# Moving one load ahead of a store on SyncE's queue, and two subtractions of GpSimd from behind the first group to behind the third

## The chip, the cores and the metric

The kernel runs on one core of a Trainium2 chip. The metric is the device time of one execution in microseconds (us), lower is better. The core has TensorE (PE, matmuls), VectorE (DVE), ScalarE (ACT), GpSimd (POOL) and SyncE (SP). Here SP issues all DMA transfers, one after the other from one queue, and stands still at each semaphore it has to wait for.

## The reference, cut to what matters

A block of a graph network with a masked softmax over 4096 nodes, followed by a feed-forward network of eight experts:

```python
x_bar = jnp.mean(x, axis=0, keepdims=True)            # x is normalised by its rows first
lQ, lK, lV = masked_x @ Wlq, x @ Wlk, x @ Wlv + blv
local_scores = jnp.where(adj_matrix, lQ @ lK.T * scale, -1e9)
max_score = max(rowmax(local_scores), global_scores, es)
le = jnp.exp(local_scores - max_score)
res = le / denom @ lV + ge / denom * gV + ee / denom * eV
x = x + jnp.maximum(res, masked_x)
...
x = x + ffn(layernorm(x))
```

Products are made in pieces: a value is split into a high part (rounded by a copy on ACT) and a low part (the value minus the high part, a subtraction on DVE or POOL), and three matmuls add high x high, high x low and low x high.

## The kernel before

The 4096 queries come in eight blocks of 512. For each block the kernel goes through 32 tiles of 128 keys: PE makes a tile of scores (`score(t)`), DVE adds the mask (`mask(t)`, L900, which reads PSUM and the tile `bias`) and keeps the running maximum (`keep(t)`, L909 for the second tile of a block, L921 for the others). ACT makes exponentials later, and PE weighs the values with them. Tile numbers t run through all blocks.

The first block is special, because the keys aren't there yet. They come in eight groups g of 512 rows of `x`, and everything that prepares group g runs beside the scores of the group before it. Names of this stage, in the order of work on a group:

- SP: `load_x(g)` (`xg`, two buffers), DVE: moments of the rows (`st`, `mv`), POOL: reciprocal deviation (`veps`, `rstd`, L764 and L766), DVE: shift (`nmr`, L1155), ACT: normalised rows (`lnf`, L1464, two buffers called even and odd).
- PE turns them (L1778), ACT and DVE split the turned rows into `lnT_hi` and `lnT_lo`.
- ACT makes the high part of the values (`vst`, L1471) and POOL the low part in two halves (`vst`, L778). SP stores `vst` to DRAM (`v_scratch`, L589 before, L592 after).
- POOL makes `bias` from the adjacency bytes (`bias_of(t)`, L703). There are two `bias` buffers, so `bias_of(t)` waits for `mask(t - 2)`.

Step g of the loop on DVE masks the tiles 4g - 4 to 4g - 1, on POOL it makes `bias` of tiles 4g - 2 to 4g + 1.

Inside this stage lie two other jobs. One prepares the queries of the second block: SP loads its masked rows (`load_masked(sp, 1)`, two transfers into `mg_raw`, L247), ACT copies the high part (`mg_hi`, L1314), POOL and DVE each subtract one half of the low part (`mg_lo`, L772 on POOL in step 1, L1162 on DVE in step 1, between the masks of tiles 2 and 3), and PE makes the queries in step 3. The other splits four weight matrices: ACT copies `w_high`, POOL subtracts `w_low` (`low_weight_matrix(n)`, L794). They are stored to DRAM in step 4 and used much later. In step 1 POOL also has `centred_values` (L786, L789).

The order of work on each engine is the order in which it is written. Semaphores alone order the engines among each other: `vlo_ready` counts halves of low values, `q_done` counts query products, `bias_ready` counts `bias` tiles.

Of the kernel before, what the change touches and what calls it, by code (L numbers as in the profile page):

```python
# [57 lines left out]
def gnn_moe_kernel(nc, x, mx, mxT, adj, wlqT, wlkT, wgkT, wgqT, wgv, bgv, wes, wlv, blv, wev, bev,  # L58
# [15 lines left out]
    with ctx:  # L74
# [25 lines left out]
        def sem(name):  # L100
            return ctx.enter_context(nc.semaphore(name))
# [13 lines left out]
        def kblocks(ap):  # L115
            return ap.rearrange("(k p) n -> p k n", p=P)
# [98 lines left out]
        def masked_parts(n):  # L215
            return (mg_raw, mg_hi, mg_lo) if n < 2 else (m_raw, m_hi, m_lo)
# [11 lines left out]
        mhi_ready, mlo_ready, mlo_0_ready, q_done = (sem(n) for n in ("mhi_ready", "mlo_ready", "mlo_0_ready", "q_done"))  # L228
# [14 lines left out]
        def load_masked(sp, n):  # L243
            raw, _, _ = masked_parts(n)
            for m in range(2):
                row = m * (N // 2) + n * RUN
                sp.dma_start(raw[:, :, m * RUN:(m + 1) * RUN], mxT[:, row:row + RUN].rearrange("(k p) q -> p k q", p=P)).then_inc(m_loaded, 16)  # L247

        def load_adjacency(sp, g):
            sp.dma_start(adj8[:, g % 2], adj[g // (KT // 4), g % (KT // 4)]).then_inc(adj_in[g % 2], 16)  # L250
# [203 lines left out]
        with nc.Block() as block:  # L454
            @block.sync
            def _(sp):
# [113 lines left out]
                def load_x(g):  # L570
                    sp.dma_start(xg[:, g % 2], x[g * CH:(g + 1) * CH].rearrange("(t p) d -> p t d", p=P)).then_inc(x_in[g % 2], 16)

                def group(g):
                    if g == 0:
                        sp.wait_ge(qw_done, 1)
                        for n, w in enumerate((wgkT, wgqT)):
                            sp.dma_start(wq_in[:, n], kblocks(w)).then_inc(wg_loaded, 16)
                        sp.wait_ge(ln_ready, 1)
                        load_x(2)
                        for n, w in enumerate((wlv, wev, attn_wT, next_wT)):  # L580
                            sp.dma_start(w_all[:, n], kblocks(w)).then_inc(w_loaded, 16)
                        sp.dma_start(wlv0_b[:, :], wlv[0].partition_broadcast(P)).then_inc(wlv_loaded, 16)
                        sp.dma_start(blv_row[:, :], blv[None, :]).then_inc(wlv_loaded, 16)
                    if 0 < g < NG - 2:
                        sp.wait_ge(ln_ready, g + 1)
                        load_x(g + 2)
                    if g > 0:
                        sp.wait_ge(vlo_ready, 2 * g)
                        sp.dma_start(v_dram[(g - 1) * TG:g * TG].rearrange("t p c -> p t c"),  # L589
                                     vst[:, (g - 1) % 2].bitcast(fp32)).then_inc(v_stored[(g - 1) % 2], 16)  # L590
                    if g == 1:
                        sp.wait_ge(q_done, 2)  # L592
                        load_masked(sp, 1)
                    if 0 < g < NG:
                        sp.wait_ge(bias_ready, 4 * g)
                        load_adjacency(sp, g + 1)
                    if g == 4:
                        sp.wait_ge(wlo_ready, 4)
                        sp.dma_start(whi_dram, w_high[:, :, :, :].bitcast(fp32)).then_inc(w_stored, 16)
                        sp.dma_start(wlo_dram, w_low[:, :, :, :].bitcast(fp32)).then_inc(w_stored, 16)  # L600
                    if g == 5:
                        sp.dma_start(wes_b[:, :], wes.partition_broadcast(P)).then_inc(wes_loaded, 16)
                        sp.wait_ge(q_done, 4)
                        for m in range(2):
                            sp.dma_start(mx0[:, 2 * m:2 * m + 2],
                                         mx[m * (N // 2):m * (N // 2) + RUN].rearrange("(t p) d -> p t d", p=P)).then_inc(mx0_loaded, 16)
                        sp.dma_start(wgv_in[:, :, :], kblocks(wgv)).then_inc(wg_loaded, 16)
                        for dst, row in ((gv_b, bgv), (bev_b, bev)):
                            sp.dma_start(dst[:, :], row.partition_broadcast(P)).then_inc(rows_loaded, 16)
# [11 lines left out]
                for g in range(NG + 1):  # L621
                    group(g)
# [74 lines left out]
            def _(pool):  # L697
                def bias_of(t):
                    if t % 4 == 0:
                        g = t // 4  # L700
                        pool.wait_ge(adj_in[g % 2], 16 * (g // 2) + 16)
                    wait(pool, masked, t - 1)
                    nc.gpsimd.tensor_scalar(bias[:, t % 2], adj8[:, t // 4 % 2, t % 4 * CH:(t % 4 + 1) * CH], -MASKED, MASKED,  # L703
                                            ALU.mult, ALU.add).then_inc(bias_ready, 1)
# [56 lines left out]
                def reciprocal_deviation(g):  # L761

                    pool.wait_ge(mv_ready, 4 * g + 4)
                    nc.gpsimd.tensor_scalar(veps[:, :], mv[:, g % 2, :, 1], EPS, 0.0, ALU.add, ALU.add).then_inc(veps_ready, 1)  # L764
                    pool.wait_ge(veps_ready, g + 1)
                    nc.gpsimd.tensor_tensor(out=rstd[:, g % 2, :], in0=veps[:, :], in1=mhalf[:, :], op=ALU.pow).then_inc(rstd_ready, 1)  # L766

                def low_queries_input(n, k):

                    raw, high, low = masked_parts(n)  # L770
                    pool.wait_ge(mhi_ready, n + 1)
                    nc.gpsimd.tensor_tensor(out=low[:, k], in0=raw[:, k], in1=high[:, k].bitcast(fp32),  # L772
                                            op=ALU.subtract).then_inc((mlo_0_ready, mlo_ready)[k], 1)

                def low_values(g, h):
                    tiles = slice(2 * h, 2 * h + 2)
                    pool.wait_ge(vhi_ready, g + 1)
                    nc.gpsimd.tensor_tensor(out=vst[:, g % 2, tiles, D:2 * D], in0=lnf[g % 2][:, tiles], in1=vst[:, g % 2, tiles, 0:D].bitcast(fp32),  # L778
                                            op=ALU.subtract).then_inc(vlo_ready, 1)

                def centred_values():

                    pool.wait_ge(w_loaded, 64)
                    pool.wait_ge(wlv_loaded, 32)
                    for k in range(KD):
                        nc.gpsimd.tensor_tensor(out=w_all[:, WLV, k], in0=w_all[:, WLV, k], in1=wlv0_b[:, :],  # L786
                                                op=ALU.subtract).then_inc(wlv_ready, 1)
                    pool.wait_ge(wlv_ready, 2)
                    nc.gpsimd.tensor_copy(w_all[0:1, WLV, 0, :], blv_row[:, :]).then_inc(wlv_ready, 1)  # L789

                def low_weight_matrix(n):
                    pool.wait_ge(whi_ready, n + 1)
                    w = (WEV, WNEXT, WLV, WATT)[n]
                    nc.gpsimd.tensor_tensor(out=w_low[:, w], in0=w_all[:, w], in1=w_high[:, w].bitcast(fp32),  # L794
                                            op=ALU.subtract).then_inc(wlo_ready, 1)
# [17 lines left out]
                for g in range(NG + 1):  # L813
                    t = 4 * g - 4
                    if g > 0:
                        bias_of(t + 2)
                    if g < NG:
                        low_values(g, 0)
                    if g > 0:
                        bias_of(t + 3)  # L820
                    if g < NG:
                        low_values(g, 1)
                    if g > 0:
                        bias_of(t + 4)
                    if 0 < g and g + 2 < NG:
                        reciprocal_deviation(g + 2)
                    if 0 < g < NG:
                        bias_of(t + 5)
                    if g == 0:
                        low_weight_matrix(0)  # L830
                        low_weight_matrix(1)
                    if g == 1:
                        low_queries_input(1, 0)
                        centred_values()
                    if g == 3:
                        low_weight_matrix(2)
                        low_weight_matrix(3)
# [1056 lines left out]
```

## Time and profile before

| what | us |
|---|---|
| median of 3 runs | 1091.56 |
| lowest and highest run | 1089.53, 1094.78 |
| the profiled execution, its own time | 1090.77 |
| its span in the profile | 1089.0 |

The profile is of one execution. Its span runs from the first to the last instruction that the profiler saw; 1.77 us of the execution's own time lie outside it. In the span PE is busy for 95%, DVE for 79%, POOL for 65% and ACT for 50%. The chain of work that ended last lies 82% on PE, 6% on DVE, 4% on POOL and 3% on transfers. The granted clock of TensorE reads 9 tenths or more in all 40 slices. The first exponentials of the first block start at 105.15 us; ahead of them lies the stage that the change touches.

### The profile page before, as it was taken

The page shows a single profiled execution, that of the slowest core. Times are in us where ns is not written, and L with a number is a line of the kernel's source. Part 1 is how long each engine was busy: PE and PEld are TensorE (multiplying, and loading weights), DVE is VectorE, ACT ScalarE, POOL GpSimd, SP SyncE. Part 2 cuts the span into 40 slices and gives each one's busy share as a digit, 9 for nine tenths or more (in the row PEclk, how much of TensorE's full clock was granted, in tenths as well). Part 3 has the DMA queues.
Part 4 walks back from the last instruction along what each step waited for, and adds up shares of the span by engine and source line. Part 5 has one row for each costly group of instructions (what it writes and reads, how often), then busy time and mean ns, then how long its engine had stood idle before and what let it go on. Part 6 is the DMA issues. An engine that isn't in the chain of part 4 may idle for free.

```text
span 1089.0 us, 15804 instructions
## 1 busy us (share of the span) xinstructions
PE 1038.3 (95%) x4996; PEld 866.9 (80%) x4996; DVE 861.0 (79%) x1531; ACT 542.5 (50%) x974; POOL 706.0 (65%) x717
## 2 busy tenths in 40 slices
PE   6868999999999999999999999998898999999998
PEld 5656888887887888788788788886687888898886
DVE  6889887897898789789879978987977775677653
ACT  5540444444444345344444444547457555655664
POOL 5764776777778678676767767768475455554451
PEclk9999999999999999999999999999999999999999
DMA  7585443553354345345325435449846547654621
GB/s 227 190 284 175 128 148 103 165 170 102 124 186 137 116 165 169 103 158 176 121 98 175 163 110 169 144 145 336 291 141 213 210 146 246 215 183 150 209 78 59
DMA packets 104341, 180.39 MB, mean 166 GB/s; under 512 B 14265, under 2 KB 45882, under 8 KB 104002
## 3 DMA queue, kind: packets, MB, share of 16 engines
q1 hardware_dynamic: 104258, 179.38, 48.8%
q8 instruction: 40, 0.66, 0.3%
q14 instruction: 43, 0.35, 0.1%
HBM read 143.63 MB, written 27.33 MB: 157 GB/s over the span
## 4 chain that ended last, share of the span: by engine, by line
PE 82%; DVE 6%; POOL 4%; DMA 3%; issue 3%; ACT 1%; SPq 0%; DVEq 0%; POOLq 0%; ACTq 0%
PE u_ps L1568 18%; PE s_ps L52 11%; PE s_ps L54 11%; PE s_ps L53 11%; PE u_ps L1575 9%; PE u_ps L52 3%; PE u_ps L53 2%; PE u_ps L54 2%; PE mt_ps L52 2%; PE mt_ps L53 2%; PE mt_ps L54 2%; POOL p_lo L711 2%; POOL m_lo L772 1%; PE mb_ps L52 1%; PE mb_ps L53 1%
## 5 line engine op out<-in xcount | busy, mean ns | idle before, releaser
L711 POOL TENSOR_TENSOR p_lo<-p_all,p_hi 128x512 fp32r<-128x512 f32 x224 | 295.4, 1319 | 172.3 <-PE u_ps L1575 104.9
L1299 ACT ACTIVATE p_hi<-scores 128x512 fp32r<-128x512 f32 x224 | 141.7, 632 | 360.4 <-DVE scores L884 360.1
L900 DVE TENSOR_TENSOR scores<-s_ps,bias 128x512 f32<-128x512 f32 x256 | 175.6, 686 | 85.2 <-PE s_ps L54 81.8
L1568 PE MATMUL u_ps<-p_hi,v_in 128*128 128x512 f32 x896 | 241.0, 391 | 0.0
L52 PE MATMUL s_ps<-q_hi,lnT_hi 128*128 128x512 f32 x512 | 201.6, 394 | 11.5 <-DVE scores L900 10.1
L54 PE MATMUL s_ps<-q_hi,lnT_lo 128*128 128x512 f32 x512 | 199.6, 390 | 0.0
L53 PE MATMUL s_ps<-q_lo,lnT_hi 128*128 128x512 f32 x512 | 199.5, 390 | 0.0
L1568 PEld LDWEIGHTS u_ps<-p_hi,v_in 128*128 128x128 f32 x896 | 167.2, 188 | 33.9
L703 POOL TENSOR_SCALAR bias<-adj 128x512 f32<-128x512 uint8 x256 | 164.2, 642 | 15.6 <-DVE scores L900 15.6
L884 DVE TENSOR_TENSOR scores<-scores,mb_ps 128x512 f32<-128x512 f32 x256 | 171.6, 677 | 0.8 <-PE mb_ps L1593 0.8
L921 DVE TENSOR_TENSOR kept_ps<-kept_ps,scores 128x512 f32<-128x512 f32 x232 | 162.2, 699 | 8.0
L1575 PE MATMUL u_ps<-p_lo,v_in 128*128 128x512 f32 x448 | 138.1, 390 | 0.2 <-POOL p_lo L711 0.2
L1305 ACT ACTIVATE p_all<-scores 128x512 f32<-128x512 f32 x224 | 138.0, 616 | 0.0
L733 POOL TENSOR_TENSOR e_lo<-raw,e_hi 128x512 fp32r<-128x512 f32 x64 | 84.0, 1315 | 71.8 <-ACT e_hi L1338 71.8
L52 PEld LDWEIGHTS s_ps<-q_hi,lnT_hi 128*128 128x128 f32 x512 | 96.2, 188 | 34.7 <-DVE scores L900 13.2
L54 PEld LDWEIGHTS s_ps<-q_hi,lnT_lo 128*128 128x128 f32 x512 | 96.2, 188 | 20.2
L53 PEld LDWEIGHTS s_ps<-q_lo,lnT_hi 128*128 128x128 f32 x512 | 96.2, 188 | 19.3
L1575 PEld LDWEIGHTS u_ps<-p_lo,v_in 128*128 128x128 f32 x448 | 84.1, 188 | 18.1 <-POOL p_lo L711 0.6
L52 PE MATMUL u_ps<-h_hi,e_hi 128*128 128x512 f32 x128 | 50.2, 392 | 0.8 <-DVE h_lo L983 0.7
L53 PE MATMUL u_ps<-h_lo,e_hi 128*128 128x512 f32 x128 | 49.9, 390 | 0.0
L54 PE MATMUL u_ps<-h_hi,e_lo 128*128 128x512 f32 x128 | 49.9, 390 | 0.0
L983 DVE TENSOR_TENSOR h_lo<-mb_ps,h_hi 128x512 fp32r<-128x512 f32 x32 | 22.1, 690 | 30.2 <-ACT h_hi L1338 30.2
(214 smaller groups left out, 1776.0 us busy)
## 6 DMA issues: line engine op xcount, KB each, us to landing
v_in<-v_scratch SPq DMA_DIRECT2D x118, 512.0 KB, 3.6
adj<-in_adj SPq DMA_DIRECT2D x64, 256.0 KB, 4.0
raw<-in_wffn SPq DMA_DIRECT2D x32, 512.0 KB, 4.9
v_scratch<-vst SPq DMA_DIRECT2D x8, 1024.0 KB, 6.3
mx<-in_mx SPq DMA_DIRECT2D x18, 256.0 KB, 6.7
xg<-in_x SPq DMA_DIRECT2D x8, 512.0 KB, 4.9
uhi_scratch<-uT_high SPq DMA_DIRECT2D x8, 512.0 KB, 2.7
ulo_scratch<-uT_low SPq DMA_DIRECT2D x8, 512.0 KB, 3.6
```

The lines of the kernel that those rows point to most:

```text
L52: nc.tensor.matmul(out, l_hi, r_hi, start=start and k == 0, stop=False)
L53: nc.tensor.matmul(out, l_hi, r_lo, start=False, stop=False)
L54: last = nc.tensor.matmul(out, l_lo, r_hi, start=False, stop=stop and k == n - 1)
L703: nc.gpsimd.tensor_scalar(bias[:, t % 2], adj8[:, t // 4 % 2, t % 4 * CH:(t % 4 + 1) * CH], -MASKED, MASKED, ALU.mult, ALU.add).then_inc(b ...
L711: nc.gpsimd.tensor_tensor(out=low_part(y), in0=whole_part(y), in1=high_part(y).bitcast(fp32), op=ALU.subtract).then_inc(plo_ready, 1)
L884: nc.vector.tensor_tensor(scores[:, y % SLOTS], scores[:, y % SLOTS], mb_ps[:, :], ALU.subtract).then_inc(centred, 1)
L900: nc.vector.tensor_tensor(scores[:, t % SLOTS], s_ps[t % 3][:, :], bias[:, t % 2], ALU.add).then_inc(masked, 1)
L921: nc.vector.tensor_tensor(top_keys[:, :] if k == LASTS else kept_ps[:, :], kept_ps[:, :], scores[:, t % SLOTS], ALU.max).then_inc(kept, 1)
L1299: nc.scalar.activation(high_part(y), scores[:, y % SLOTS], ACT.Exp, scale=SCALE).then_inc(phi_ready, 1)
L1305: nc.scalar.activation(whole_part(y), scores[:, y % SLOTS], ACT.Exp, scale=SCALE).then_inc(pall_ready, 1)
L1568: nc.tensor.matmul(u_ps[d][:, :], values[:, x % 2, at:at + P], high_part(x), start=k == 0 and part == 0, stop=False)
L1575: last = nc.tensor.matmul(u_ps[d][:, :], values[:, x % 2, d * P:(d + 1) * P], low_part(x), start=False, stop=k == LASTS)
```

## The change

Two pieces of code move, and nothing is added or taken away:

```diff
                     if 0 < g < NG - 2:
                         sp.wait_ge(ln_ready, g + 1)
                         load_x(g + 2)
+                    if g == 1:
+                        sp.wait_ge(q_done, 2)
+                        load_masked(sp, 1)
                     if g > 0:
                         sp.wait_ge(vlo_ready, 2 * g)
                         sp.dma_start(v_dram[(g - 1) * TG:g * TG].rearrange("t p c -> p t c"),
                                      vst[:, (g - 1) % 2].bitcast(fp32)).then_inc(v_stored[(g - 1) % 2], 16)
-                    if g == 1:
-                        sp.wait_ge(q_done, 2)
-                        load_masked(sp, 1)
                     if 0 < g < NG:
                         sp.wait_ge(bias_ready, 4 * g)
                         load_adjacency(sp, g + 1)
...
                     if 0 < g < NG:
                         bias_of(t + 5)
-                    if g == 0:
+                    if g == 2:
                         low_weight_matrix(0)
                         low_weight_matrix(1)
                     if g == 1:
```

The first hunk is SP's queue in step 1. Before the change, from the load of two small rows in step 0 to the loads of step 2:

```order
L582 DMA wlv_b<-in_wlv 128x256
L583 DMA blv_row<-in_blv 1x256
L571 DMA xg<-in_x 128x4x256
L589 DMA v_scratch<-vst 128x4x512
L247 DMA mg_raw<-in_mxT 128x2x256 x2
L250 DMA adj_54<-in_adj 128x2048
```

The same place after the change:

```order
L582 DMA wlv_b<-in_wlv 128x256
L583 DMA blv_row<-in_blv 1x256
L571 DMA xg<-in_x 128x4x256
L247 DMA mg_raw<-in_mxT 128x2x256 x2
L592 DMA v_scratch<-vst 128x4x512
L250 DMA adj_54<-in_adj 128x2048
```

The two transfers into `mg_raw` stand in front of the store of the first group's values, and so in front of its wait for `vlo_ready`.

The second hunk is POOL's order. This is the piece of the difference at the end of step 0 and the start of step 1 (a minus is a row that is gone):

```order
 L766 TENSOR_TENSOR rstd<-veps,mhalf 128x4
 L778 TENSOR_TENSOR vst<-lnf_even,vst 128x2x256 x2
-L794 TENSOR_TENSOR w_low<-w_all,w_high 128x512 x2
 L703 TENSOR_SCALAR bias<-adj_54 128x512
 L778 TENSOR_TENSOR vst<-lnf_odd,vst 128x2x256
```

The two subtractions no longer stand between the low values of the first group and the `bias` of tile 2. This is the piece at the end of step 2 and the start of step 3, where the first `bias` is that of tile 9 and the next that of tile 10:

```order
 L764 TENSOR_SCALAR veps<-mv 128x4
 L766 TENSOR_TENSOR rstd<-veps,mhalf 128x4
-L703 TENSOR_SCALAR bias<-adj_54 128x512 x2
+L703 TENSOR_SCALAR bias<-adj_54 128x512
+L794 TENSOR_TENSOR w_low<-w_all,w_high 128x512 x2
+L703 TENSOR_SCALAR bias<-adj_54 128x512
 L778 TENSOR_TENSOR vst<-lnf_odd,vst 128x2x256
```

They now stand between the `bias` of tile 9 and that of tile 10, ahead of the low values of the fourth group. The other engines' orders are the same in both kernels.

## Rows read from the trace of the kernel before

**Rows 1.** Busy time of each engine by stretch, us from the span's start

```profile
core 0: us, PE busy (x) PEld busy (x) DVE busy (x) ACT busy (x) POOL busy (x), PEclk, DMA share, GB/s
31.00:35.00 4.00, 0.97 (x4) 0.67 (x4) 2.10 (x5) 2.21 (x5) 2.26 (x5) 1.00 0.70 214
...
105.00:1089.00 984.00, 959.69 (x4644) 805.64 (x4642) 777.03 (x1337) 499.34 (x886) 640.67 (x628) 1.00 0.47 159
```

**Rows 2.** Chain that ended last, 16 to 110 us: start us, us, what

```profile
23.90 0.38 SPq L589
...
24.87 6.88 DMA mg_raw<-in_mxT
31.78 1.06 ACT mg_hi L1314
```

**Rows 3.** Timeline of DVE: start us, us, what, [idle before <-releaser]

```profile
24.49 1.18 DVE L909 TENSOR_TENSOR kept_ps<-scores 128x512 f32<-128x512 f32 x1
25.58 1.39 DVE L1147 BATCH_NORM_STATS2 st<-xg 128x6 f32<-128x256 f32 x4
...
32.87 0.69 DVE L1162 TENSOR_TENSOR mg_lo<-mg_raw,mg_hi 128x512 fp32r<-128x512 f32 x1 [3.93 <-ACT mg_hi L1314]
...
34.87 0.68 DVE L900 TENSOR_TENSOR scores<-s_ps,bias 128x512 f32<-128x512 f32 x1
...
39.28 1.39 DVE L1147 BATCH_NORM_STATS2 st<-xg 128x6 f32<-128x256 f32 x4
...
43.81 0.69 DVE L900 TENSOR_TENSOR scores<-s_ps,bias 128x512 f32<-128x512 f32 x1
```

**Rows 4.** Timeline of SP's queue: issues into the DMA queue

```profile
19.49 0.39 SPq L571 DMA_DIRECT2D xg<-in_x  x1
...
29.86 1.17 SPq L571 DMA_DIRECT2D xg<-in_x  x1
```

**Rows 5.** Us from issue to landing, of the issues at 19.49, 24.87 and 29.86

```profile
xg<-in_x SPq DMA_DIRECT2D x1, 512.0 KB, 3.8
...
mg_raw<-in_mxT SPq DMA_DIRECT2D x1, 256.0 KB, 6.9
...
xg<-in_x SPq DMA_DIRECT2D x1, 512.0 KB, 5.4
```

**Rows 6.** Busy time by stretch of 1 us, for the DMA columns

```profile
19.00:20.00 1.00, 1.00 (x6) 0.80 (x5) 0.95 (x7) 1.00 (x2) 0.00 (x0) 1.00 0.11 38
...
23.00:24.00 1.00, 1.00 (x9) 0.90 (x7) 1.00 (x3) 0.05 (x2) 1.00 (x2) 1.00 0.00 0
```

**Rows 7.** Timeline of POOL

```profile
23.83 2.99 POOL L794 TENSOR_TENSOR w_low<-w_all,w_high 128x512 fp32r<-128x512 f32 x2
...
27.58 1.28 POOL L778 TENSOR_TENSOR vst<-lnf_odd,vst 128x512 fp32r<-128x512 f32 x1 [0.17 <-ACT vst L1471]
28.83 0.62 POOL L703 TENSOR_SCALAR bias<-adj 128x512 f32<-128x512 uint8 x1
...
34.24 0.62 POOL L703 TENSOR_SCALAR bias<-adj 128x512 f32<-128x512 uint8 x1 [1.65 <-DVE scores L900]
...
39.98 1.30 POOL L778 TENSOR_TENSOR vst<-lnf_even,vst 128x512 fp32r<-128x512 f32 x1 [1.43 <-ACT vst L1471]
...
43.09 0.62 POOL L703 TENSOR_SCALAR bias<-adj 128x512 f32<-128x512 uint8 x1
...
45.01 1.20 POOL L703 TENSOR_SCALAR bias<-adj 128x512 f32<-128x512 uint8 x2
48.78 1.29 POOL L778 TENSOR_TENSOR vst<-lnf_odd,vst 128x512 fp32r<-128x512 f32 x1 [2.57 <-ACT vst L1471]
```

**Rows 8.** Timeline of ACT

```profile
26.45 1.05 ACT L1471 ACTIVATE vst<-lnf_odd 128x1024 fp32r<-128x1024 f32 x1
```

**Rows 9.** One line or tile, whole run: duration ns min/median/max, first and last start

```profile
L909 DVE TENSOR_TENSOR kept_ps<-scores x8: 699/701/1175, 24.5 to 647.3; 128x512 f32<-128x512 f32 x8
...
L794 POOL TENSOR_TENSOR w_low<-w_all,w_high x4: 1277/1284/1762, 23.8 to 55.6; 128x512 fp32r<-128x512 f32 x4
```

## The prediction

> **What bounds the kernel now.** I began with the busy time by stretch. From 105 us to the end PE is busy for 959.69 of 984.00 us and sets the pace [rows 1]; the change moves nothing there. What it can win or lose lies ahead of that, in the stage in which the keys arrive. There the stretch from 31 to 35 us stands out: PE is busy for 0.97 of 4.00 us, and DVE for 2.10 [rows 1]. The granted clock is 1.00 in all these stretches [rows 1], so the clock plays no part.
>
> The chain that ended last says what the hole waits for: SP's store at 23.90, behind it the load into `mg_raw` issued at 24.87, which takes 6.88 us, then ACT's copy `mg_hi` at 31.78 [rows 2]. On DVE the same hole is the 3.93 us ahead of `mg_lo` at 32.87 [rows 3]. DVE works in order, so the masks of tiles 3 and 4 stand behind `mg_lo`, and PE waits for their score buffers. So 3.93 us of DVE is the most that the load can give back at this place.
>
> POOL is the second thing to read, since it runs through the same stage and hands a `bias` to each mask. It idles twice behind that hole: 1.65 us at 34.24, waiting for a mask, and 1.43 us at 39.98, waiting for ACT's `vst` [rows 7].
>
> **The load, moved.** Ahead of it in SP's new order stands only the load of `x` issued at 19.49 [rows 4]; its own wait, for the first query products, is over by then, since PE has begun to score with them. So it goes out at about 19.9 us, some 4.4 us earlier than before (its second transfer went out at 24.87 [rows 2] and now does at 20.4). The queue is nearly empty: the DMA share is 0.11 from 19 to 20 us, and 0.00 from 23 to 24, when the load of `x` has landed in 3.8 us [rows 5, 6]. Before, the load lay behind a 1 MB store and took 6.9 us [rows 5]. Now 0.5 MB of `x` and 0.5 MB of masked rows follow each other. From the 3.8 us of `x` as the lower end and the 6.9 us as the upper, the second transfer, issued at about 20.4, lands between 24.2 and 27.3 us. ACT gets to it at 27.4 to 27.5, after `vst` (26.45 plus 1.05) [rows 8]. Even the late end is in time, and the load leaves the chain. The store that it passes comes out at most a transfer later; nobody needs it until ACT writes that buffer again, for the third group.
>
> **What is late next.** `mg_hi` then ends at about 28.5 on ACT (it takes 1.06 [rows 2]) and DVE, through with the second `keep` by 28.9 at the latest, goes straight on. But the next mask, of tile 3, needs its `bias`, and POOL makes that at 28.83, behind a half of `vst` that starts at 27.58 because ACT's `vst` ends at 27.5 [rows 7, 8]. Nothing in the change moves that ACT instruction. So POOL becomes the bound. From 28.83 to the end of the `bias` of tile 8 (43.09 plus 0.62, 43.71) it needs 14.88 us, of which 1.65 and 1.43 are idle [rows 7]; the work is 11.80 us. With both idles gone that `bias` ends at 40.63, which is **3.08 us** earlier. They do go: the mask of tile 3 is done by about 31, POOL wants it at 32.6; ACT's `vst` follows the shifted DVE, about 0.6 us ahead of POOL.
>
> DVE is close behind. From the mask of tile 4 to that of tile 8 it needs 8.94 us (34.87 to 43.81 [rows 3]); it can start at about 31.35, when POOL has made that `bias`, and is ready at 40.3, 0.3 us ahead of POOL. The next load of `x` lands at about 35.3 (29.86 plus 5.4 [rows 4, 5]); DVE wants it at 35.8 (39.28 less 3.5 [rows 3]), half a microsecond of cover. If that is gone, the first 0.3 us cost nothing.
>
> **A collision.** At 28.6 DVE's `mg_lo` meets POOL in the middle of a `vst` half; before, POOL stood idle at that moment. What that costs is seen at 24.49: `keep` of the first block, which reads two tiles in SBUF, took 1.18 us where the seven others of its form took 0.70, beside POOL's first `w_low` [rows 3, 9]; and one of the `w_low` took 1.76 in place of 1.28 [rows 9]. So DVE waited for POOL's instruction to end, and then POOL's next one for most of DVE's. I expect the same at `mg_lo`: it waits for 28.86, takes 0.69 [rows 3], and the `bias` of tile 3 behind it comes 0.6 us late. Nothing excludes that POOL gets in first (0 us on POOL, and `mg_lo` loses 0.6 on DVE instead, which has only 0.3 to spare); I take **0.6 us off**, the end nearer to the row at 24.49. The Trainium skill ("SBUF — State Buffer", Who interferes with whom) states it so: a VectorE instruction with two inputs in SBUF and a GpSimd instruction that reads SBUF exclude each other for the whole instruction, and who comes first decides. The trace agrees, with 1.18 against 0.70 us. By that page the sum is 2.5 us, without it 3.1.
>
> **The two subtractions, moved.** At their old place they ended at 26.8 (23.83 plus 2.99 [rows 7]), and POOL then did one `bias` and idled for 0.17 us before `vst` at 27.58 [rows 7]. So taking them away lets nothing on POOL start earlier than 27.58 but the `bias` of tile 2, which DVE doesn't want before 27.0. It frees DVE's `keep` at 24.49 of 0.48 us, which ends in the wait for the `bias` of tile 3. Their gain by themselves is nothing.
>
> At the new place there is a hole. Behind the two `bias` at 45.01 POOL idles for 2.57 us until ACT's `vst` of the fourth group [rows 7]; both ends of that hole hang on the same `rstd` of POOL, so it stays as long when all moves forward. The pair takes twice 1.284, 2.57 us, where nothing interferes [rows 9], and 2.99 at most [rows 7]. So it just fits, or is 0.42 us too long; DVE runs only instructions with an input from PSUM or with one input there, but for the shift `nmr`, which comes during the `bias` ahead of it. I take **0** and keep 0.42 for the range. The `bias` of tile 10, now behind the pair, comes when `vst` would start and has about a microsecond before DVE gets to it.
>
> **Sum.** 3.08 less 0.6 less 0 is 2.5 us. Behind tile 8 every wait of the stage is between engines that all moved by the same amount, so the shift passes to 105 us and from there to the end. The profiled execution took 1090.77 and would take 1088.3; it lies 0.8 below the median of the runs, so the median goes from 1091.56 to **1089.1**.
>
> **The rivals.**
>
> *Full gain.* `mg_lo` costs POOL nothing and POOL's idles go whole, or DVE's idle is what counts: 3.1 to 3.9 us, 1087.7 to 1088.5. For it: it's the size of the hole. Against it: the `bias` at 28.83 can't start earlier, and the row at 24.49. Chance 0.25.
>
> *The load is no earlier in effect.* It crowds the load of `x`, so that DVE's moments at 25.58 start late by what `mg_lo` wins, or it lands after 31 anyway: 0 us, 1091.6. Against it: an `x` landed in 3.8 us, 23.3, leaves 2.3 us of cover [rows 3, 5], and the queue is first in, first out as far as the trace shows. Chance 0.08.
>
> *The pair takes back more than the load gives*, the side on which the kernel gets slower. Its place is POOL between the `bias` of tiles 9 and 10. If ACT's `vst` comes sooner after the `bias` than now, there is no hole, and `vst`, the next `bias` tiles, SP's loads behind them and the masks are late by the whole pair, 2.57 to 2.99 us, and by another 0.6 for `nmr` if it meets the pair: 3.2 to 3.6 against 2.5, 1.1 us slower at the worst, 1092.7. It decides from a hole under 0.1 us on. Against it: the hole of 2.57 [rows 7]. Chance 0.07.
>
> **How the numbers follow.** The forecast, a gain of 2.0 to 2.6 us, has 0.55; 0.05 is left for what I don't see. About 0.5% (5.5 us) can be told from no change here. The three runs of before lie 5.3 us apart, so a median of three moves by some 2 us, an estimate from that spread. The gain of 2.5 has to grow by 3 us to count as faster: 0.08 of the forecast, 0.25 of the full gain and half of the unseen, 0.13 in all. Slower by 5.5 us takes something that no row shows: 0.04. The rest, 0.83, is within 0.5%. The range goes from the full gain less the spread of the runs, 1085.5, to no gain and a little of that spread, 1092.2.
>
> **What the changed profile shows.** If I'm right, the issue into `mg_raw` stands at about 19.9 us, ACT's `mg_hi` at 27.5 with no wait for a transfer, and DVE's `mg_lo` at 28.6, longer than 0.69. POOL runs from 28.8 to 43 without a gap of a microsecond. The mask of tile 8 starts near 41.3 and the first exponential at 102.6, in place of 43.81 and 105.15. `w_low` lies at about 43 and POOL's wait for ACT behind it is nearly gone. I'm wrong if `mg_hi` still waits for a transfer, if DVE's moments wait for `x`, or if the shift at tile 8 has changed by the first exponential.

## The result, and the profile after

The changed kernel takes 1088.68 us (median of 20 runs, 1086.37 to 1090.42), the kernel before 1090.53 in the same comparison (20 runs, 1086.99 to 1094.78). The ratio is 0.9983, with a 95% interval of 0.9975 to 0.9990: 1.85 us less. In two later comparisons the same code gave 0.9968 (0.9956 to 0.9979) and 0.9980 (0.9970 to 0.9991). The profiled execution took 1087.54 us, with a span of 1085.8.

SP's queue after the change, in the columns of [rows 4]:

```profile
18.13 0.39 SPq L571 DMA_DIRECT2D xg<-in_x  x1
18.57 1.01 SPq L247 DMA_DIRECT2D mg_raw<-in_mxT  x2
22.68 0.37 SPq L592 DMA_DIRECT2D v_scratch<-vst  x1
```

The two transfers stand ahead of the store. They landed 4.6 and 5.4 us after their issue, where the second took 6.9 before [rows 5]. The load of `x` ahead of them took 5.0 us where it took 3.8 [rows 5]; it landed at about 23.1, some 0.75 us ahead of DVE's moments, which start at 23.88 below without a wait. This execution began faster: the mask of tile 0 starts at 18.75 us, where it started at 19.98 before. So times are best read from there.

ACT after, to be read beside [rows 8] and the copy in [rows 2]:

```profile
25.23 1.05 ACT L1471 ACTIVATE vst<-lnf_odd 128x1024 fp32r<-128x1024 f32 x1
26.18 1.04 ACT L1314 ACTIVATE mg_hi<-mg_raw 128x1024 fp32r<-128x1024 f32 x1
```

The copy follows `vst` with no wait. DVE after, the rows that answer to [rows 3]:

```profile
23.27 0.70 DVE L909 TENSOR_TENSOR kept_ps<-scores 128x512 f32<-128x512 f32 x1
23.88 1.40 DVE L1147 BATCH_NORM_STATS2 st<-xg 128x6 f32<-128x256 f32 x4
...
27.25 0.95 DVE L1162 TENSOR_TENSOR mg_lo<-mg_raw,mg_hi 128x512 fp32r<-128x512 f32 x1 [0.25 <-ACT mg_hi L1314]
28.78 0.69 DVE L900 TENSOR_TENSOR scores<-s_ps,bias 128x512 f32<-128x512 f32 x1 [0.58 <-POOL bias L703]
...
30.64 0.69 DVE L900 TENSOR_TENSOR scores<-s_ps,bias 128x512 f32<-128x512 f32 x1 [0.37 <-POOL bias L703]
...
39.92 0.69 DVE L900 TENSOR_TENSOR scores<-s_ps,bias 128x512 f32<-128x512 f32 x1 [0.43 <-POOL bias L703]
```

The wait ahead of `mg_lo` fell from 3.93 to 0.25 us, and in its place DVE waits three times for POOL: at tiles 3, 4 and 8, for 0.37 to 0.58 us. POOL after, beside [rows 7]:

```profile
26.36 1.29 POOL L778 TENSOR_TENSOR vst<-lnf_odd,vst 128x512 fp32r<-128x512 f32 x1 [3.12 <-ACT vst L1471]
27.61 1.07 POOL L703 TENSOR_SCALAR bias<-adj 128x512 f32<-128x512 uint8 x1
...
31.83 0.62 POOL L703 TENSOR_SCALAR bias<-adj 128x512 f32<-128x512 uint8 x1
...
36.08 1.29 POOL L778 TENSOR_TENSOR vst<-lnf_even,vst 128x512 fp32r<-128x512 f32 x1
...
41.70 2.56 POOL L794 TENSOR_TENSOR w_low<-w_all,w_high 128x512 fp32r<-128x512 f32 x2
44.22 0.62 POOL L703 TENSOR_SCALAR bias<-adj 128x512 f32<-128x512 uint8 x1
44.89 1.29 POOL L778 TENSOR_TENSOR vst<-lnf_odd,vst 128x512 fp32r<-128x512 f32 x1
```

Behind the row at 26.36 no row of POOL shows a wait until 63.13 us; those of 1.65, 1.43 and 2.57 us are gone. The chain that ended last has changed engines with it: where it ran over the store, the transfer and ACT's copy [rows 2], it now runs over POOL, the pair included, and then meets the next transfer:

```profile
26.36 1.29 POOL vst L778
27.65 1.02 POOL bias L703
...
41.74 2.52 POOL w_low L794 x2
...
56.92 8.83 DMA xg<-in_x
65.77 1.41 DVE st L1147 x4
```

The following table has the stage by kernel in us, from the starts of DVE's masks and of the first exponential on ACT, one profile each. From the mask of tile 8 to that of tile 16, where the pair's new place lies, all 13 profiles take 18.55 to 18.61 us, with the pair there or without it.

| kernel | tile 0 to 8 | tile 16 to 20 | tile 28 to 32 | tile 0 to first exponential | ratio to before (95% interval) |
|---|---|---|---|---|---|
| before | 23.83 | 11.27 | 8.51 | 85.17 | 1 |
| changed | 21.17 | 11.61 | 10.05 | 84.39 | 0.9983 (0.9975 to 0.9990) |
| changed, second profile | 21.14 | 11.24 | 8.52 | 82.46 | 0.9968 (0.9956 to 0.9979) |
| changed, third profile | 21.15 | 11.18 | 10.06 | 83.95 | 0.9980 (0.9970 to 0.9991) |
| load alone | 21.12 | 11.57 | 10.05 | 84.31 | 0.9982 (0.9971 to 0.9994) |
| pair alone | 24.07 | 11.22 | 8.51 | 85.35 | 1.0006 (0.9993 to 1.0019) |
| one input in SBUF | 20.69 | 11.17 | 8.51 | 81.60 | 0.9963 (0.9951 to 0.9975) |
| pair in step 1 | 23.57 | 11.15 | 8.51 | 84.79 | 1.0000 (0.9987 to 1.0012) |
| DVE's half later | 22.19 | 11.12 | 10.07 | 84.89 | 0.9984 (0.9969 to 1.0000) |
| score first | 21.15 | 11.29 | 8.51 | 82.52 | 0.9968 (0.9953 to 0.9983) |
| load of x first | 21.16 | 8.44 | 8.52 | 80.05 | 0.9958 (0.9943 to 0.9973) |
| load of x first, again | 21.16 | 8.44 | 10.07 | 81.60 | 0.9953 (0.9936 to 0.9971) |
| load of x and score first | 21.15 | 8.45 | 8.51 | 80.03 | 0.9938 (0.9921 to 0.9955) |

### The profile page after: what moved, and what is told of

Its sections match the earlier page's. It is cut to its first block, busy times and chain, and to the rows that moved or that the text cites. A ratio compares the mean times of both kernels' runs of the same rounds, so it can differ in the third digit from the quotient of the medians.

```text
span 1085.8 us, 15804 instructions
## 1 busy us (share of the span) xinstructions
PE 1039.4 (96%) x4996; PEld 866.9 (80%) x4996; DVE 860.4 (79%) x1531; ACT 542.6 (50%) x974; POOL 706.3 (65%) x717
## 4 chain that ended last, share of the span: by engine, by line
PE 79%; DVE 6%; POOL 6%; DMA 3%; issue 3%; ACT 2%; SPq 1%; DVEq 0%; POOLq 0%; ACTq 0%
PE u_ps L1568 18%; PE s_ps L52 11%; PE s_ps L54 11%; PE s_ps L53 11%; PE u_ps L1575 9%; PE u_ps L52 2%; PE u_ps L54 2%; PE u_ps L53 2%; PE mt_ps L52 2%; PE mt_ps L53 2%; PE mt_ps L54 2%; POOL p_lo L711 2%; POOL m_lo L772 1%; PE mb_ps L52 1%; PE mb_ps L53 1%
```

## The experiments

**The load alone.** The changed kernel with the pair back in step 0:

```diff
-                    if g == 2:
+                    if g == 0:
                         low_weight_matrix(0)
                         low_weight_matrix(1)
```

> The load moved, the pair of subtractions left at its old place. Measured in the trace from the start of the mask of tile 0 to that of tile 8: 23.83 us before, 21.17 us after. My theory (the load alone gives the gain, POOL from the half of vst behind it is the bound, the pair's old place costs nothing): 21.2 to 21.8 us, the upper end if keep at the pair is still stretched from 0.70 to 1.2 us and mg_lo comes later; time 1.4 to 2.6 us below before. The rival (the two moves need each other, because the pair holds up POOL ahead of bias): about 23 us or more, and no gain in time.

It gives the whole gain: 21.12 us, ratio 0.9982. DVE and POOL of this kernel show that the collision only changed places:

```profile
24.74 1.18 DVE L909 TENSOR_TENSOR kept_ps<-scores 128x512 f32<-128x512 f32 x1
...
29.10 1.14 DVE L1162 TENSOR_TENSOR mg_lo<-mg_raw,mg_hi 128x512 fp32r<-128x512 f32 x1
```

```profile
24.08 2.99 POOL L794 TENSOR_TENSOR w_low<-w_all,w_high 128x512 fp32r<-128x512 f32 x2
...
27.83 1.29 POOL L778 TENSOR_TENSOR vst<-lnf_odd,vst 128x512 fp32r<-128x512 f32 x1 [0.17 <-ACT vst L1471]
29.08 0.63 POOL L703 TENSOR_SCALAR bias<-adj 128x512 f32<-128x512 uint8 x1
29.66 1.74 POOL L778 TENSOR_TENSOR vst<-lnf_odd,vst 128x512 fp32r<-128x512 f32 x1
```

`keep` is stretched by the pair again, `mg_lo` comes later and meets a `bias`, and the `vst` half behind it takes 1.74 in place of 1.29. POOL loses 0.45 us as in the changed kernel.

**The pair alone.** The kernel before with the pair in step 2:

```diff
-                    if g == 0:
+                    if g == 2:
                         low_weight_matrix(0)
                         low_weight_matrix(1)
```

> The pair moved behind the third group, the load left behind the store. My theory: 23.8 us from the mask of tile 0 to that of tile 8 (within 0.3), no change in time that can be measured, POOL's wait of 2.57 us for ACT's vst of the fourth group shrinks to under 0.2. The rival (the pair's move carries part of the gain): under 23.0 us and at least 0.8 us of time.

No gain: 24.07 us and a ratio of 1.0006. The pair fits its new hole here too; POOL has `w_low` at 46.20 for 2.56 us, one `bias`, and `vst` at 49.39 with no wait. DVE's wait at `mg_lo` grew to 4.90 us, because `keep` no longer met the pair and DVE came earlier to the same late load.

**One input in SBUF.** DVE's half of `mg_lo` takes the running maximum in PSUM for its first input, so the low part of half of the second block's queries is replaced by other numbers:

```diff
+                    dve.wait_ge(kept, 2)
-                    nc.vector.tensor_tensor(low[:, 1], raw[:, 1], high[:, 1].bitcast(fp32), ALU.subtract).then_inc(mlo_ready, 1)
+                    nc.vector.tensor_tensor(low[:, 1], kept_ps[:, :], high[:, 1].bitcast(fp32), ALU.subtract).then_inc(mlo_ready, 1)
```

> The changed kernel, in which DVE's half of mg_lo subtracts from the running maximum in PSUM and not from the masked rows in SBUF: same shape, same place, but one input in SBUF only, and so the low part of half of the second block's queries is replaced by other numbers. My theory (DVE's two inputs in SBUF and POOL's instruction exclude each other, for 0.45 us of POOL): mg_lo takes 0.70 in place of 0.95 us, the bias behind it 0.62 in place of 1.07, and tile 8 comes 0.4 to 0.5 us sooner after tile 0 (20.7 us). The rival (no collision, POOL is late there for another reason): 21.2 us and the bias still longer than 1 us.

DVE's instruction, and POOL's `bias` behind the first half of `vst`:

```profile
30.95 0.69 DVE L1163 TENSOR_TENSOR mg_lo<-kept_ps,mg_hi 128x512 fp32r<-128x512 f32 x1 [0.25 <-ACT mg_hi L1315]
```

```profile
30.06 1.29 POOL L778 TENSOR_TENSOR vst<-lnf_odd,vst 128x512 fp32r<-128x512 f32 x1 [3.12 <-ACT vst L1472]
31.31 0.62 POOL L703 TENSOR_SCALAR bias<-adj 128x512 f32<-128x512 uint8 x1
```

0.69 in place of 0.95, 0.62 in place of 1.07, and tile 8 comes 0.48 us sooner (20.69). So the collision is shown, and its price: the instruction has the same shape, the same place and the same wait for ACT, and differs only in where one input lies and what numbers that holds. Without the collision tile 8 comes 3.14 us sooner than before the change, where POOL's two idles alone make 3.08.

**The pair where POOL has no hole.** The changed kernel with the pair behind `centred_values` in step 1:

```diff
                         low_queries_input(1, 0)
                         centred_values()
+                        low_weight_matrix(0)
+                        low_weight_matrix(1)
```

> The changed kernel with the pair placed in step 1, behind the preparation of the value weights, where POOL has no hole left. My theory (POOL is the bound there): tile 8 comes about 2.5 us later after tile 0 than in the changed kernel, 23.5 to 23.8 us, and the gain in time is lost (within 0.7 us of before). The rival (the pair is hidden wherever it stands, DVE or ACT is the bound): 21.2 us and the gain stays at about 1.9 us.

Tile 8 comes at 23.57, 2.40 later, and the ratio is 1.0000. POOL's row, and DVE's mask of tile 6:

```profile
36.51 2.51 POOL L794 TENSOR_TENSOR w_low<-w_all,w_high 128x512 fp32r<-128x512 f32 x2
38.99 0.61 POOL L703 TENSOR_SCALAR bias<-adj 128x512 f32<-128x512 uint8 x1
```

```profile
39.70 0.69 DVE L899 TENSOR_TENSOR scores<-s_ps,bias 128x512 f32<-128x512 f32 x1 [1.98 <-POOL bias L703]
```

The pair's time shows up as DVE's wait for a `bias`. So POOL is the bound up to tile 8 after the change. In time it's less clear: the medians, 1089.89 and 1091.26 us before, lie further apart than the ratio says.

**DVE's half later, the load not moved.** The kernel before, with one line of DVE's order changed:

```diff
-                        if i == 2 and g == 1:
+                        if i == 2 and g == 2:
                             low_queries_input(1)
```

> The kernel before, load and pair at their old places, with DVE's half of mg_lo moved from step 1 to step 2, behind the masks of tiles 5 and 6. If the hole came of DVE's order (it stood at an instruction that nobody needs yet) and the transfer itself is in time for the rest: 21.2 to 22.0 us from tile 0 to tile 8, and 1.2 to 2.6 us of time gained, without the load being any earlier. The rival (ACT stands at its copy and holds up the turned keys behind it, so the lateness passes on): 23 us or more.

22.19 us lies between what the two theories gave, nearer to mine. ACT still stands 4.53 us at its copy, and the turned keys behind it come late, but that passes on only 0.47 us:

```profile
33.58 1.29 DVE L1171 TENSOR_TENSOR lnT_lo<-u_ps,lnT_hi 128x512 fp32r<-128x512 f32 x2 [0.47 <-ACT lnT_hi L1484]
...
39.15 1.67 DVE L1162 TENSOR_TENSOR mg_lo<-mg_raw,mg_hi 128x512 fp32r<-128x512 f32 x1
```

At its later place `mg_lo` meets a whole half of `vst` and takes 1.67 us. Up to the mask of tile 4 this kernel is even ahead of the changed one (11.43 against 11.89 us after the mask of tile 0); it loses that and more behind it. 1.64 of the 2.66 us could be had without an earlier load; so most of the gain at tile 8 can be had either way, by the earlier load or by leaving DVE's instruction until it is needed. The ratio, 0.9984 (0.9969 to 1.0000), is too wide to tell the two theories apart in time.

**The changed kernel again, twice.** For the stretch from tile 28 to 32, where the first profile was 1.54 us slower than before:

> The changed kernel once more, for a second profile of it. The question is the stretch from the mask of tile 28 to that of tile 32, 8.51 us before and 10.05 us in the profile after, where the granted clock fell to 1.2 GHz for some 3 us behind a wait of TensorE of 1.84 us. If the fall belongs to this kernel (my theory, since the kernel with the load alone has it at the same place, and the others don't): 10.05 again. If it is chance (the rival): 8.51. Tile 0 to tile 8: 21.2 us by both. Time within 1 us of the changed kernel's median of 1088.7.

> The changed kernel, on the same chip as the next two. By the theory that the early part is the same in every execution and the fall of the clock at tile 28 to 32 is chance: 21.1 to 21.2 us from tile 0 to tile 8, and 82.5 us from the mask of tile 0 to the first exponential without a fall there, 84.3 with one. Time about 0.997 of before.

8.52 and 10.06 us. So my theory that the slow stretch belongs to this kernel fell: of 13 profiles of all kernels five have it (10.05 to 10.07), two of three of the changed one, and no profile has anything between. What differs is TensorE's clock. The first profile of the changed kernel, by stretches of 2 us, in the columns of [rows 1]:

```profile
86.00:88.00 2.00, 0.17 (x1) 0.00 (x0) 1.90 (x9) 0.00 (x0) 0.40 (x1) 1.00 0.99 358
88.00:90.00 2.00, 2.00 (x9) 1.71 (x10) 1.93 (x4) 0.00 (x0) 0.67 (x2) 0.76 0.69 226
90.00:92.00 2.00, 2.00 (x7) 1.51 (x6) 1.79 (x4) 0.00 (x0) 0.77 (x2) 0.50 0.53 150
```

And its second profile, in the same place of the program:

```profile
88.00:90.00 2.00, 0.54 (x5) 0.54 (x5) 1.90 (x8) 0.00 (x0) 0.00 (x0) 1.00 1.02 341
90.00:92.00 2.00, 2.00 (x11) 1.66 (x10) 1.93 (x5) 0.00 (x0) 1.20 (x2) 1.00 0.39 139
```

In both TensorE stands for some 1.9 us ahead of it, waiting for DVE; the first row is of the first profile, the second of the second:

```profile
88.00 0.71 PE L1829 MATMUL mb_ps<-xbar_c,ones 128*128 128x128 f32 x4 [1.84 <-DVE xbar_c L1202]
```

```profile
89.47 0.71 PE L1829 MATMUL mb_ps<-xbar_c,ones 128*128 128x128 f32 x4 [1.87 <-DVE xbar_c L1202]
```

In the one the granted clock then falls to 0.50, which is 1.2 GHz, and in the other it stays at 2.4 GHz. Eleven of the 13 profiles have this wait. Its length doesn't tell the five with a fall (1.84 to 1.89 us) from the six without (1.85 to 1.88).

**The score first.** In the last step of the first block TensorE makes one more tile of scores ahead of the product for which it waits:

```diff
                         if g == NG:
+                            score(t + 2)
                             pe.wait_ge(xbar_ready, 2)
...
-                        score(t + 2)
+                        if g < NG:
+                            score(t + 2)
                         score(t + 3)
```

> The changed kernel in which TensorE, in the last step of the first block, makes the scores of tile 30 ahead of the small product for which it waits for DVE, not behind it. If the wait is what lets the clock fall (my theory): the wait shrinks from 1.84 us to under 0.6, the clock stays at 2.4 GHz there, tile 28 to 32 takes 8.5 us or less, and the time falls by 1.3 to 2.0 us against the changed kernel. The rival (the fall has another cause, and comes anyway): 10 us.

8.51 us; the wait shrank to 0.49 us and the clock stayed at 2.4 GHz, but there is no gain over the changed kernel of the same comparison (both 0.9968). Since the profile of that one had no fall of the clock there either, this decides nothing on what the wait has to do with it, and the one other profile with the short wait (0.48 us, both edits below), which has no fall either, is too little. That stays open.

**The load of x first.** The next transfer of the chain, 8.83 us at 56.92, lies behind two 1 MB stores of the split weights. They move behind it:

```diff
                     if 0 < g < NG - 2:
                         sp.wait_ge(ln_ready, g + 1)
                         load_x(g + 2)
+                    if g == 5:
+                        sp.wait_ge(wlo_ready, 4)
+                        sp.dma_start(whi_dram, ...)
+                        sp.dma_start(wlo_dram, ...)
...
-                    if g == 4:
-                        sp.wait_ge(wlo_ready, 4)
-                        sp.dma_start(whi_dram, ...)
-                        sp.dma_start(wlo_dram, ...)
```

> The changed kernel with the two 1 MB stores of the split weights behind the load of the last group's x instead of ahead of it. If the load of x, which lands 8.8 us after its issue behind these stores, is the next wait on the path (my theory): DVE's wait of 3.25 us for x goes, tile 16 to tile 20 takes 8.2 to 8.7 us in place of 11.6, time 2.5 to 3.5 us below the changed kernel. The rival (DVE's mask of tile 20 now waits for the stores, or POOL is late anyway): over 10 us from tile 16 to 20 and under 1.2 us of time.

> The load of the last group's x ahead of the two stores, once more, to see what of the 2.45 us that its early part gives (80.0 us from the mask of tile 0 to the first exponential, against 82.5) reaches the time: 2.0 to 3.0 us below the changed kernel of the same call. The rival (it is given back later): under 1 us.

In the changed kernel DVE waits for it:

```profile
65.77 1.40 DVE L1147 BATCH_NORM_STATS2 st<-xg 128x6 f32<-128x256 f32 x4 [3.25 <-DMA xg<-in_x]
```

With the stores behind it the load lands in 4.7 us, and DVE no longer waits:

```profile
62.70 1.39 DVE L1147 BATCH_NORM_STATS2 st<-xg 128x6 f32<-128x256 f32 x4
```

Tile 16 to 20 takes 8.44 us both times. The first comparison gave 1.47 us over the changed kernel, less than I expected; the second 4.04 (1084.64 against 1088.68), more. Each is a difference of two medians of 6 to 12 runs; by the ratios of the table it is 1.1 and 2.9 us, and the early part says 2.4.

**Both.** The two last edits together:

> The load of x ahead of the two stores, and the scores of tile 30 ahead of the small product. If the reordering on TensorE only guards against a fall of the clock that comes by chance: 80.0 us from the mask of tile 0 to the first exponential, time within 0.7 us of the kernel with the load of x ahead alone. The rival (it takes a wait off the path of its own): 79.5 us or less.

80.03 us to the first exponential, and the lowest time of all: 1083.69 us, 0.9938 (0.9921 to 0.9955). Beside the load of x first alone (1084.64) that is 0.95 less, where I had given 0.7; the early parts differ by 0.02 us only where the clock stays up, so I don't put it down to the reordering.

## Why the prediction was right, point by point

**What the load gives back** was right in place and size. Tile 8 comes 2.66 us sooner after tile 0, where 2.5 were forecast; in three profiles it's 2.66 to 2.69. POOL, and neither the transfer nor DVE, is what holds it there: that was argued from POOL's two idles, and the pair placed in step 1 shows it. Both idles went. With the collision taken away the gain is 3.14 us, against the 3.08 of the two idles. But the moved load is not the only way to it, as DVE's half done later shows: 1.64 us came without it. The prediction saw that the masks stood behind `mg_lo` on DVE, but not that `mg_lo` could come later.

**The collision** at `mg_lo` was there, for 0.45 us of POOL in place of 0.6; that is nearly the whole difference between 2.5 and 2.66, and it is shown by the kernel with one input in PSUM. The nearer price stood in the rows from which the 0.6 was taken: there POOL's `w_low` took 1.76 in place of 1.28 us [rows 9], 0.48 more. The rule in the Trainium skill ("SBUF — State Buffer", Who interferes with whom), that a VectorE instruction with two inputs in SBUF and a GpSimd one that reads SBUF exclude each other, agrees with these rows: `mg_lo` takes 0.95 us with two such inputs and 0.69 with one.

**The rival of a load no earlier in effect** had a true part: the load of `x` did take longer beside the moved one, 5.0 us for 3.8. It cost nothing, since some 0.75 us of cover were left.

**The pair** gave nothing by leaving its old place, since with the load alone tile 8 comes at 21.12 and with both at 21.17. It costs nothing at its new place, since the stretch from tile 8 to 16 takes 18.60 us with the load alone and 18.61 with both. Its hole of 2.57 us was as tight as forecast; the `vst` behind it follows within 0.1 us. Without a hole the pair costs 2.40, for which the rival had 2.57 to 2.99.

**What was wrong** is the step that the shift passes from tile 8 to the first exponential and from there to the end, and ahead of it the sentence that the clock plays no part, since it reads 1.00 in the stretches that I looked at. The shift passes unchanged to tile 16. In the profile after, of the 2.66 us there are 2.32 left at tile 28, since the stretch from tile 16 to 20, where DVE waits for the next load of `x`, took 0.34 longer; after the fall of the clock 0.78 are left at the first exponential. A shift that changes on this way was one of the prediction's own signs of being wrong. Neither loss comes in every execution: the second profile of the changed kernel, with 11.24 us from tile 16 to 20 and no fall, has 2.71 at the first exponential. So the mechanism does pass, and in a single execution the clock takes it or not. The three comparisons of medians give 1.85, 3.15 and 2.11 us, 2.4 on average; the first lies under the 2.0 to 2.6 us that were forecast, the second above.

**The median forecast**, 1089.1 us, came within half a microsecond of 1088.68, and that is in part luck. The three runs from which it starts lay 1.03 us above the median of 20 (1091.56 against 1090.53), and the gain in that comparison was 0.65 us smaller than 2.5; the two errors nearly cancel.

**The time of the stage's ends** was wrong in the same way: 41.3 and 102.6 were forecast for tile 8 and the first exponential, 39.92 and 103.14 came, because the execution began 1.23 us sooner and then lost 0.34 and 1.54.

## What to carry to other kernels

A hole behind a late load is worth no more than the next engine's idle time beside it: add up that engine's work between two fixed points, and take off its idles. Ask too whether the instruction that stands in the hole has to stand there: most of this gain could also be had by doing it later. Work off the path can be moved for nothing into a hole whose two ends move together, but its length has to be known to a tenth of a microsecond. And where a gain is a few microseconds, read it between two instructions of the stage itself; the time of an execution holds falls of the clock that are as large.

## What the runs showed of the hardware that had not been expected

TensorE's clock falls to 1.2 GHz for short times, at places that change between executions of the same code. In the profile before it stands at 0.69 on average from 760 to 765 us, which a page in 40 slices with one digit each shows as 9; the second profile of the changed kernel has 0.50 from 14 to 16 us. The early part of a profile up to the mask of tile 0 took 18.75 to 22.47 us in 13 profiles whose programs are the same up to there, and the part from the first exponential to the end 982.6 to 986.0 us in the three profiles of the changed kernel. Between the mask of tile 32 and that of tile 255, where TensorE is kept busy (623.40 of 628.73 us before), all 13 profiles lie between 628.70 and 628.91 us. Why the clock falls at one of two equal waits and not at the other, the runs don't settle.
